# Softmax scaling of the graph attention layer moved from GpSimd to VectorE, with re-sorted instruction orders

## The edit

The probabilities of a graph are multiplied by the reciprocal of their row sum on DVE instead of on GpSimd, in an instruction that takes the reciprocal as a scalar for each partition where the former one broadcast it along the row. Who waits for what is otherwise kept. All orders are new (START; a few of its rows are shown):

```diff
 START = dict(
-    exp=(40.84, 45.2, 51.28, 48.19, 50.63, 61.01, 58.96, 55.3),
-    reciprocal=(41.61, 45.73, 52.31, 48.72, 51.46, 61.55, 59.59, 55.9),
-    normalise_probs=(42.23, 45.97, 52.74, 49.57, 52.26, 62.71, 59.82, 56.73),
-    product=(43.75, 46.85, 53.57, 50.02, 52.74, 63.19, 60.38, 57.21),
+    exp=(42.29, 46.36, 51.65, 48.82, 52.03, 62.17, 59.68, 56.14),
+    reciprocal=(42.82, 47.1, 52.18, 49.58, 52.99, 62.74, 60.2, 56.66),
+    normalise_probs=(43.0, 47.47, 52.81, 50.04, 53.75, 63.11, 60.58, 57.03),
+    product=(43.41, 47.81, 53.23, 50.38, 54.09, 63.91, 61.05, 57.64),
...
-    ah=(50.27, 52.4, 59.99, 56.87, 63.97, 69.26, 65.95, 63.59),
+    ah=(51.97, 53.43, 60.72, 58.66, 67.29, 70.0, 66.95, 64.03),
...
-    conv3=(75.94, 77.02, 80.58, 81.26, 84.22, 83.42, 82.34, 83.9),
-    residual3=(77.79, 78.13, 82.35, 82.01, 85.05, 84.24, 83.09, 84.61),
+    conv3=(71.89, 77.76, 81.32, 82.72, 84.95, 84.15, 83.08, 84.62),
+    residual3=(77.39, 82.43, 83.81, 83.47, 85.78, 84.98, 84.48, 85.34),
...
-            def normalise_probs(q):
-                s, g = divmod(q, PAIR)
-                pool.wait_ge(s_recip, nth("reciprocal", q))
-                nc.gpsimd.tensor_tensor(probs[s][:, g, :], probs[s][:, g, :],
-                                        rowsum[s][:, g:g + 1].broadcast_to([P, N]), ALU.mult).then_inc(s_probs, 1)
...
+            def normalise_probs(q):
+                s, g = divmod(q, PAIR)
+                dve.wait_ge(s_recip, nth("reciprocal", q))
+                nc.vector.tensor_scalar(probs[s][:, g, :], probs[s][:, g, :], rowsum[s][:, g:g + 1], None,
+                                        ALU.mult).then_inc(s_probs, 1)
```

More of the change, by code:

```diff
@@ L6 @@
 START = dict(
[L7 to L73, removed]
@@ L74 @@
-    exp=(40.84, 45.2, 51.28, 48.19, 50.63, 61.01, 58.96, 55.3),
-    reciprocal=(41.61, 45.73, 52.31, 48.72, 51.46, 61.55, 59.59, 55.9),
-    normalise_probs=(42.23, 45.97, 52.74, 49.57, 52.26, 62.71, 59.82, 56.73),
-    product=(43.75, 46.85, 53.57, 50.02, 52.74, 63.19, 60.38, 57.21),
-    elu_exp=(44.57, 47.92, 54.37, 51.01, 55.03, 64.55, 61.39, 58.66),
-    elu_relu=(45.08, 48.39, 54.79, 51.53, 56.28, 64.97, 61.81, 59.17),
-    residual2=(45.79, 48.84, 55.24, 51.98, 58.3, 66.21, 62.26, 59.65),
@@ L81 @@
[L81 to L85, removed]
-    ah=(50.27, 52.4, 59.99, 56.87, 63.97, 69.26, 65.95, 63.59),
-    ah_out=(53.6, 53.34, 60.74, 59.84, 67.33, 70.03, 66.71, 64.81),
-    ah_lo=(54.24, 53.84, 61.24, 60.93, 68.32, 70.44, 67.2, 65.9),
@@ L89 @@
[L89 to L99, removed]
@@ L100 @@
-    support3_out=(None, None, None, None, 83.73, 82.66, None, None),
-    conv3=(75.94, 77.02, 80.58, 81.26, 84.22, 83.42, 82.34, 83.9),
-    residual3=(77.79, 78.13, 82.35, 82.01, 85.05, 84.24, 83.09, 84.61),
-    store=(177.79, 178.13, 182.35, 182.01, 185.05, 184.24, 183.09, 184.61),
+    keep_warm=(6.3, 8.18, 10.05, 12.22),
+    heads_hi=(10.74,),
+    heads_lo=(11.41,),
+    gcn_hi=(21.25,),
+    gcn_lo=(26.21, 26.89),
+    att_cols=(19.17,),
+    att_hi=(21.76,),
+    att_lo=(29.75, 22.48),
@@ new lines @@
+    conv1_w_hi=(26.78,),
+    conv1_w_lo=(36.77, 29.06),
+    conv2_w_hi=(37.93,),
+    conv2_w_lo=(54.68, 40.74),
+    conv3_w_hi=(22.78,),
+    conv3_w_lo=(32.45, 23.49),
+    bias_less_one=(21.53,),
+    stats0=(3.06, 5.02, 9.07, 8.75, 9.93, 9.62, 12.73, 13.87),
+    variance0=(3.51, 5.65, 9.52, 9.38, 10.38, 10.48, 13.18, 14.32),
+    scale0=(3.77, 5.91),
+    normalise0=(5.34, 6.77, 10.79, 11.1, 12.1, 12.42, 17.08, 17.4),
+    scale0p=(None, 9.78, 10.84, 14.58),
+    transpose0g=(5.8, 7.23),
@@ new lines @@
+    relu0g=(6.28, 7.72),
+    project0g=(7.4, 8.84),
+    project_out=(10.03, 16.39, 18.05, 26.07),
+    transform=(10.9, 17.51, 21.8, 27.1),
+    transform_out=(12.09, 18.75, 23.3, 28.28),
+    to_nodes=(12.74, 19.41, 28.42, 30.67),
+    nodes_out=(14.48, 20.77, 30.65, 32.97),
+    scores=(13.57, 19.8, 24.76, 28.93),
+    mask_scores0=(15.76, 21.15, 26.12, 31.75),
+    tanh0=(17.1, 23.78, 28.76, 33.44),
+    mask_scores1=(17.71, 22.87, 27.25, 30.23),
+    tanh1=(19.83, 24.73, 29.71, 31.53),
+    attend=(20.94, 25.84, 31.3, 34.56),
@@ new lines @@
+    attend_out=(22.29, 27.29, 32.47, 35.72),
+    back=(22.94, 27.94, 33.2, 36.45),
+    residual0=(24.0, 25.04, 28.8, 29.14, 34.19, 34.53, 37.35, 38.28),
+    degrees=(18.84, 15.1, 15.43, 24.72),
+    lap_a=(19.33, 16.33, 33.14, 25.21),
+    adj_mask=(20.59, 39.0, 16.89, 33.99),
+    lap_b=(28.38, 15.64, 31.76, 30.5),
+    lap_c=(31.19, 36.2, 37.46, 43.16),
+    transpose0=(None, 11.56, 13.13, 18.07),
+    relu0=(None, 12.56, 13.88, 19.23),
+    relu0_lo=(None, 13.28, 14.51, 22.28),
+    project=(None, 14.55, 16.07, 23.34),
@@ new lines @@
+    normalise1=(24.46, 25.5, 29.48, 33.47, 35.45, 35.2, 38.02, 39.46),
+    square1=(25.67, 34.65, 31.13, 37.53, 37.13, 41.07, 47.11, 39.84),
+    scale1=(27.58, 35.24, 34.14, 39.01, 39.95, 43.74, 47.93, 41.56),
+    transpose1=(26.78, 33.02, 33.64, 33.87, 36.22, 37.72, 42.86, 40.82),
+    relu1=(27.78, 34.39, 35.04, 36.21, 36.87, 40.82, 43.95, 43.69),
+    relu1_lo=(28.38, 34.86, 36.04, 36.62, 37.69, 42.43, 45.33, 44.81),
+    gcn=(29.86, 35.41, 38.27, 38.98, 39.99, 43.96, 48.95, 45.58),
+    gcn_out=(31.36, 36.96, 40.48, 40.09, 41.2, 45.66, 51.72, 46.7),
@@ new lines @@
+    laplacian=(32.16, 37.6, 42.08, 40.7, 42.75, 50.13, 52.31, 47.33),
+    residual1=(33.08, 38.61, 43.19, 41.59, 43.58, 51.14, 53.36, 48.49),
+    normalise2=(33.73, 39.2, 44.56, 42.17, 44.3, 52.55, 53.93, 49.0),
+    square2=(36.47, 41.78, 44.94, 42.67, 45.6, 53.27, 54.72, 49.63),
+    scale2=(38.03, 42.37, 46.98, 44.53, 46.19, 53.86, 55.5, 50.32),
+    transpose2=(34.13, 39.82, 46.3, 42.57, 44.7, 52.95, 54.33, 49.85),
+    relu2=(35.3, 40.3, 46.84, 43.07, 45.34, 53.67, 55.63, 50.38),
+    relu2_lo=(35.71, 40.87, 47.65, 43.97, 46.05, 54.19, 56.1, 50.81),
@@ new lines @@
+    wh=(36.89, 41.37, 48.12, 44.87, 46.64, 54.77, 56.92, 51.29),
+    wh_out=(39.08, 43.34, 49.27, 46.0, 47.75, 56.52, 58.08, 52.42),
+    spread=(39.7, 43.87, 49.8, 46.53, 50.02, 57.76, 58.61, 53.12),
+    z_out=(40.57, 44.48, 50.13, 47.5, 50.65, 60.55, 58.95, 55.38),
+    logits=(41.98, 45.15, 50.54, 48.3, 51.53, 61.53, 59.35, 55.83),
+    exp=(42.29, 46.36, 51.65, 48.82, 52.03, 62.17, 59.68, 56.14),
+    reciprocal=(42.82, 47.1, 52.18, 49.58, 52.99, 62.74, 60.2, 56.66),
+    normalise_probs=(43.0, 47.47, 52.81, 50.04, 53.75, 63.11, 60.58, 57.03),
@@ new lines @@
+    product=(43.41, 47.81, 53.23, 50.38, 54.09, 63.91, 61.05, 57.64),
+    elu_exp=(44.21, 48.55, 54.19, 51.39, 55.12, 64.67, 61.9, 58.44),
+    elu_relu=(46.38, 49.26, 55.5, 52.22, 57.54, 65.2, 62.32, 59.0),
+    residual2=(47.14, 49.71, 56.71, 53.03, 60.76, 66.12, 62.78, 59.53),
+    stats3=(47.98, 50.22, 57.21, 55.18, 61.2, 66.57, 63.76, 60.25),
+    variance3=(48.88, 50.73, 57.86, 56.01, 62.65, 67.02, 64.69, 61.08),
+    scale3=(49.14, 51.19, 58.12, 56.29, 62.91, 67.28, 64.95, 61.34),
+    normalise3=(50.9, 52.78, 60.06, 57.59, 65.37, 68.42, 66.29, 63.26),
@@ new lines @@
+    residual2_bias=(57.34, 79.07, 66.21, 70.49, 71.17, 69.1, 68.34, 72.56),
+    ah=(51.97, 53.43, 60.72, 58.66, 67.29, 70.0, 66.95, 64.03),
+    ah_out=(53.93, 54.45, 61.47, 59.41, 70.68, 70.94, 67.71, 65.11),
+    ah_lo=(54.52, 54.87, 61.89, 59.85, 71.1, 71.4, 68.13, 67.11),
+    conv1=(55.48, 62.37, 72.57, 68.6),
+    conv1_out=(56.88, 63.75, 73.6, 69.7),
+    conv1_hi=(57.95, 64.78, 74.83, None),
+    conv1_lo=(58.4, 65.52, 75.28, None),
+    support2=(59.83, 59.15, 66.26, 67.73, 76.32, 77.04, 74.0, 71.23),
@@ new lines @@
+    support2_out=(61.06, 60.8, 68.91, 69.18, 77.36, 78.28, 76.9, 72.53),
+    conv2=(61.5, 70.34, 78.9, 78.12),
+    conv2_out=(62.55, 71.21, 79.76, 78.88),
+    conv2_hi=(63.42, 72.16, 80.72, None),
+    conv2_lo=(64.08, 72.91, 81.15, None),
+    support3=(65.51, 64.82, 75.6, 74.56, 83.44, 82.0, 79.85, 80.44),
+    support3_out=(None, None, None, None, 84.47, 83.04, None, None),
+    conv3=(71.89, 77.76, 81.32, 82.72, 84.95, 84.15, 83.08, 84.62),
+    residual3=(77.39, 82.43, 83.81, 83.47, 85.78, 84.98, 84.48, 85.34),
@@ L104 @@
+    store=(177.39, 182.43, 183.81, 183.47, 185.78, 184.98, 184.48, 185.34),
     load_x=(0, 2, 3.5, 5),
@@ L111 @@
     load_convs=(17,),
[L112 to L115, removed]
+    support3_hi=(69.44, 65.86, 76.64, 77.62, None, None, 81.08, 83.31),
+    support3_lo=(69.85, 67.42, 77.05, 81.76, None, None, 82.09, 84.15),
+    adjT_hi=(66.78, 77.88, None, 41.47),
+    adjT_lo=(69.79, 78.37, None, 71.86),
 )
@@ L464, in _ @@
                       lap_a=inverse_degree, lap_b=laplacian_sum, lap_c=laplacian_scale,
-                      normalise_probs=normalise_probs, residual2_bias=residual2_bias),
+                      residual2_bias=residual2_bias),
                  dict(bias_less_one=bias_less_one))
@@ L784, in _ @@
                       gcn_out=gcn_out, residual1=residual1,
-                      relu2_lo=chunks_lo(2), logits=logits, reciprocal=reciprocal, elu_relu=elu_relu,
```

(1 more changed line is left out.)

## The computation

```python
h = relu(layernorm(x)); x = x + L0(h, adj)      # tanh attention with 8 heads
h = relu(layernorm(x)); x = x + L1(h, adj)      # normalised Laplacian convolution
h = relu(layernorm(x)); x = x + L2(h, adj)      # graph attention, below
h = relu(layernorm(x)); x = x + L3(h, adj)      # three graph convolutions

def L2(hidden_state, adjacent_matrix, W, a):
    Wh = hidden_state @ W
    e = leaky_relu(Wh @ a[:256] + swap(Wh @ a[256:]), 0.2)
    attention = where(adjacent_matrix > 0.5, e, -9e15)
    attention = softmax(attention, axis=1)
    return elu(attention @ Wh)
```

## Where the time went without the edit

| | before |
|---|---|
| time, median of 3 runs | 91.35 us |
| profiled execution, its own time | 92.01 us |
| span of the profiled core | 90.2 us |
| PE busy | 83.6 us (93%) |
| DVE busy | 69.0 us (77%), 214 instructions |
| ACT busy | 65.9 us (73%) |
| POOL (GpSimd) busy | 54.7 us (61%), 130 instructions |
| granted TensorE clock | 0.999 of full speed on this core |
| POOL L440, scaling of probabilities | x8, 3.5 us, 440 ns each |

### Its profile

One profiled execution on the slowest core, in us unless ns is written; L12 is line 12 of the kernel. 1 busy time (PEld: TensorE's weight loads), 2 busy tenths in 40 slices (PEclk: granted clock), 3 DMA queues, 4 the chain that ended last, 5 costly groups with the idle time before them and its releaser, 6 DMA issues.

```text
span 90.2 us, 2322 instructions; the slowest of 8 cores (88.7 to 90.2 us)
## 1 busy us (share of the span) xinstructions
PE 83.6 (93%) x798; PEld 75.9 (84%) x798; DVE 69.0 (77%) x214; ACT 65.9 (73%) x180; POOL 54.7 (61%) x130
## 2 busy tenths in 40 slices
PE   5979389999999999999999989999999999999970
PEld 5969278987988877999899978979999999999940
DVE  0244679999968998999999999989999345237680
ACT  6011555399999999996998999999995974377210
POOL 3140574305999897788788869893870960794000
PEclk9999999999999999999999999999999999999999
DMA  1998999950000000000000000000000000003055
GB/s 48 111 232 238 270 272 230 329 184 13 0 7 4 0 11 4 0 0 7 0 0 0 0 0 0 4 0 7 0 0 0 0 11 0 0 0 116 1 176 172
DMA packets 6155, 5.52 MB, mean 61 GB/s; under 512 B 640, under 2 KB 5376, under 8 KB 6144
## 3 DMA queue, kind: packets, MB, share of 16 engines
q1 hardware_dynamic: 6144, 5.38, 22.8%
HBM read 4.33 MB, written 1.05 MB: 60 GB/s over the span
## 4 chain that ended last, share of the span: by engine, by line
PE 52%; DVE 29%; DMA 8%; issue 4%; SPq 2%; ACT 1%; DVEq 0%
PE bank L795 27%; PE score_ps L795 21%; DMA x_in<-x 8%; DVE hT_r_lo L677 4%; DVE scores_sb L692 4%; DVE xn L663 4%; DVE x_res L702 3%; DVE u L712 3%; DVE x_res L718 2%; PE bank L846 2%; DVE x_out L777 1%; ACT scores_sb L534 1%; PE bank L896 1%; DVE probs L727 1%; DVE stats L635 1%
## 5 line engine op out<-in xcount | busy, mean ns | idle before, releaser
L401 POOL TENSOR_TENSOR rstd<-rstd,minus_half 128x1 f32<-128x1 f32 x16 | 9.2, 573 | 1.3
L692 DVE TENSOR_TENSOR scores_sb<-score_ps,adjT 128x1024 f32<-128x1024 f32 x8 | 9.6, 1218 | 0.4 <-issue 0.3
L534 ACT ACTIVATE scores_sb<-scores_sb 128x1024 f32<-128x1024 f32 x8 | 8.3, 1060 | 2.2 <-DVE scores_sb L692 2.1
L630 DVE BATCH_NORM_STATS2 stats<-x_in 128x6 f32<-128x256 f32 x8 | 3.2, 419 | 6.1 <-DMA x_in<-x 6.1
L795 PE MATMUL score_ps<-zeros 128*128 128x128 f32 x36 | 6.7, 346 | 1.0 <-POOL zeros L359 1.0
L795 PEld LDWEIGHTS score_ps<-zeros 128*128 128x128 f32 x36 | 6.2, 259 | 1.0 <-POOL zeros L359 1.0
L500 ACT ACTIVATE squared<-xn 128x256 f32<-128x256 f32 x16 | 6.7, 419 | 0.2 <-DVE xn L663 0.2
L663 DVE TENSOR_SCALAR xn<-x_res,sums 128x256 f32<-128x256 f32 x16 | 5.6, 360 | 0.1
L458 POOL TENSOR_TENSOR x_res<-x_res,b_sb 128x256 f32<-128x256 f32 x8 | 5.6, 730 | 0.0
L412 POOL TENSOR_TENSOR rstd<-rstd,minus_half 128x1 f32<-128x1 f32 x8 | 5.0, 625 | 0.0
L575 ACT ACTIVATE hT<-bank,columns_sb 128x256 f32<-128x256 f32 x8 | 3.8, 472 | 1.6 <-PE bank L795 1.5
(11 more groups left out here) (199 smaller groups left out, 344.0 us busy)
## 6 DMA issues: line engine op xcount, KB each, us to landing
out_x<-x_out SPq DMA_DIRECT2D x8, 128.0 KB, 1.8
x_in<-x SPq DMA_DIRECT2D x3, 256.0 KB, 6.9
W_sb<-w_conv SPq DMA_DIRECT2D x3, 256.0 KB, 6.0
adjT<-adj_t SPq DMA_DIRECT2D x4, 128.0 KB, 6.5
adj_in<-adj SPq DMA_DIRECT2D x4, 128.0 KB, 5.7
x_in<-x SPq DMA_DIRECT2D x2, 128.0 KB, 3.0
Wp_sb<-w_heads SPq DMA_DIRECT2D x1, 256.0 KB, 4.9
Wg_sb<-w_gcn SPq DMA_DIRECT2D x1, 256.0 KB, 5.3
```

The costliest lines, as they stand in the source:

```text
L401: nc.gpsimd.tensor_tensor(inv_std, inv_std, minus_half[:, 0:1], ALU.pow).then_inc(s_rstd[l], 1)
L534: nc.scalar.activation(t, t, ACT.Tanh).then_inc(s_tanh[i], 1)
L692: nc.vector.tensor_tensor(scores_sb[s % SCORE_BUFFERS][:, part(i, HALF), :].rearrange("p r (c n) -> p (r c) n", n=PN), score_ps[:, part(i, ...
```

## Timing with the edit

Slower: a run takes 1.3% more time than it did.

The changed kernel takes 92.52 us (median of 4 runs, 92.14 to 92.68) against 91.35 us; the ratio is 1.0127 with a 95% interval of 1.0101 to 1.0153. That is 1.17 us slower, where 0.45 us was forecast, and inside the range of 91.0 to 92.6. The profiled executions took 92.01 us before and 92.54 after, so a trace of the kernel before stands for a run 0.66 us above its median.

A forecast was written before the change was run, and what follows sets the result against it. The prediction took VectorE's (DVE's) list to set the time where the attention layer begins, with PE carrying the chain behind it. Its terms, +0.7 + 0.1 - 0.3 = +0.5 us, gave 91.8 us, range 91.0 to 92.6.

The forecast's parts named there:

- DVE's list sets the time in the attention layer, and four instructions there cost 0.7 us: Where the attention layer begins, DVE's list leads; the four graphs scaled by 53 us cost 4 x 0.17 = 0.7 us.
- 0.17 us for each instruction: Estimated cost of each new DVE scaling, between the reciprocal's 0.14 us and the 0.29 us of the mask with row minimum.
- The other four cost 0.1 us, as PE leads: The four later scalings come while PE leads and only in part delay what PE will need, say 0.1 us.
- A credit of 0.3 us for the shorter handover and a freer GpSimd: No handover to GpSimd and back between reciprocal and product: 0.3 us won, mostly from GpSimd's inverse deviations coming sooner.
- Nothing for the end of the kernel, and nothing for the new orders: The sum had no term for either; the last residual's planned start, 85.78 against 85.05, only pointed the same way.
- The way to the other side: Quicker handover feeds PE earlier throughout, about 0.6 us faster, 90.8 us; faster by over 0.2% had chance 0.22.

## Review

### Why the prediction had the sign and missed over half of the size

**The main cause.** VectorE's list has little room for eight more instructions, and the orders rebuilt to make room for them lose as much elsewhere. The changed kernel is 1.17 us slower (92.52 against 91.35). In the traces, counted from the first score matmul, 0.72 us are lost before PE's last long stretch begins at the last adjacency product of the fourth layer (58.00 us instead of 57.28) and 0.63 us between the last residual and the end (3.17 us instead of 2.54); the first scores come 0.16 us earlier in the profiled run (13.18 us instead of 13.34). The scaling itself is hardly in it. With it left out of both kernels they differ in their orders alone, and the new orders still lose: 58.00 us against 57.26 up to that product, 3.20 against 2.43 at the end, and in the timed runs 1.27 us over the kernel before (92.41 against 91.14) where the old orders lose 0.08 (91.35 against 91.27). So the loss of the changed kernel is that of its orders. With the scaling moved to DVE and every order kept, the kernel lost 1.13 us (92.27 against 91.14): there, 0.60 us were the eight instructions in DVE's list and 0.50 us one scaling that waited for a GpSimd instruction. The new orders avoid that wait and hide the instructions, but a loss of the same size comes in elsewhere.

**DVE's list sets the time in the attention layer, and four instructions there cost 0.7 us.** Right in direction, too large for the four. In the old lists, once no collision is in the way, the first three cost 0.30 us (PE reaches the third product at 37.80 us instead of 37.50) and all eight 0.60 (57.88 against 57.28). In the trace only three graphs are scaled by 53 us; the fourth follows at 54.56 us. The step was read from the chain of the slowest core, which lay on DVE from 35 to 53 us. In the nine microseconds in which DVE was busy for 8.77, though, PE was busy for all 9.00, and on five of the eight cores only 1.0 us of the chain from 33 to 56 us lies on DVE (12.9 to 16.8 us on the other three). On core 7 of the same profile it is on PE almost all that time and on DVE only around 51 us:

```profile
50.01 0.72 PE bank L795 x6
50.73 0.06 issue
...
51.53 0.35 DVE xn L663
51.89 0.14 issue
52.02 0.41 PE score_ps L863 x2
```

PE and DVE are close to a tie there, and a chain shows only who came last.

**0.17 us for each instruction.** The chain's pieces and the starts in the trace give 0.20 us; small.

**The other four cost 0.1 us, as PE leads.** Too small. In the old lists, with only those four on DVE, 0.41 us were lost (57.69 against 57.28). 0.39 us of this is a single scaling of 0.67 us instead of 0.28 beside GpSimd's split of a weight; this wait for the other engine was in no term. With all eight on DVE and that collision taken away, the last five still added 0.30 us (from 0.30 us at the third product to 0.60).

**A credit of 0.3 us for the shorter handover and a freer GpSimd.** This step failed. With the scaling left out of the kernel before altogether it took 91.35 us against 91.27, and it reached the last adjacency product 57.26 us behind the first score matmul instead of 57.28. Nothing could be won there, and the prediction had seen the reason: PE showed no wait for the probabilities. Without the credit its sum is +0.8 us, and 0.72 us was measured up to PE's last long stretch; that the two lie close is luck, as the 0.72 us isn't the time of these instructions.

**Nothing for the end of the kernel, and nothing for the new orders.** This step failed too. The orders were called the uncertain part and used only as a hint of direction, by their planned start of the last residual. They move two steps near the end so that the last six stores of 128 KB leave without a pause, and the end comes 3.17 us behind the last residual instead of 2.54. With those two steps put back the tail was 2.47 us; PE then lost 0.36 us to a new wait, and the kernel's time didn't fall (92.69 us).

**The way to the other side.** A quicker handover that feeds PE earlier throughout was given as the case for 90.8 us. It is excluded by the run of the kernel before without any scaling (91.35 against 91.27 us).

**The counterfactual that surprised.** Leaving the scaling out of the changed kernel gained nothing (92.41 us, where the kernel before took 91.14; the last adjacency product comes at 58.00 us from the first scores with the scaling and without). So in the new lists the 0.72 us isn't DVE's occupancy by these instructions any more, but the orders'. The traces show where it is lost instead. PE is 0.52 us late at the third score product of the first layer (11.51 us instead of 10.99), far ahead of the attention layer, after a wait of 0.37 us for a copy by ScalarE that the old order doesn't have. By the second product of the attention layer the lag is 0.19 us, by the eighth 0.39, and 0.33 more come between that one and the last adjacency product, where PE shows no wait. It isn't that the new lists are good for the old kernel either: with GpSimd scaling they took 94.43 us. No run put the first layer's order back alone, so how much of its 0.52 us reaches the end stays open, and so does the cause of the last 0.33 us.

### What to carry to other kernels

Before moving work off an engine with slack, leave that work out of the kernel once: if the time doesn't move (91.35 against 91.27 us here), its present place is free and the move has nothing to win there. Price a move with the orders kept and with them rebuilt, since here both came to the same 1.1 to 1.2 us from different parts (0.60 occupancy and 0.50 collision in the one, 0.72 of order and 0.63 of crowded stores in the other). Where all orders change, compare the times at which the busiest engine reaches points with the same steps behind it: here that put 0.52 us of loss into a layer that the change didn't mean to touch. Read the chain on more than the slowest core, and look at the spacing of the last stores in any new order.

### What the runs showed of the hardware that was not expected

A 128 x 128 f32 scaling on DVE, SBUF to SBUF with a scalar for each partition, was held while a GpSimd instruction on 128 x 256 f32 ran: it took 0.77 us instead of 0.28 (0.77 or 0.78 us on all eight cores) and ended 0.08 us behind GpSimd's (53.94 against 53.86 us). The Trainium skill, page "SBUF — State Buffer", section "SBUF: two separate sides", says that DVE in a two-port mode and GpSimd share a port pair which is "an exclusive lock, not a bandwidth split", held by whoever starts first for the whole instruction; for this scaling and for the one of 0.67 us the trace agrees. The page "VectorE: DVE Perf Modes" of the Trainium skill, section "The perf-mode tier table", lists tensor_scalar on fp32 in SBUF at twice the base rate. No run here tried the scaling in another form.

Other DVE instructions were held too. In the kernel before, one mask with its row minimum took 0.49 us instead of 0.29 beside GpSimd's scaling, on every core; with the new orders and the scaling on GpSimd, a cast of 128 x 512 took 0.81 us instead of 0.43 beside GpSimd's bias addition on 128 x 256. But not every GpSimd instruction holds DVE. In the changed kernel (core 7) one on 128 x 1 began 0.16 us ahead of a scaling and by its record ended 0.20 us behind it, and the scaling took its usual 0.28 us; here the measurement goes against the rule of the lock and decides:

```profile
47.38 0.64 POOL L401 TENSOR_TENSOR rstd<-rstd,minus_half 128x1 f32<-128x1 f32 x1
...
47.54 0.28 DVE L734 TENSOR_SCALAR probs<-probs,rowsum 128x128 f32<-128x128 f32 x1
```

Statistics on DVE that read what the instruction just ahead of them writes left a hole that an independent scaling filled for nothing: 0.56 us from start to start without it, 0.54 us with it in between.

Six stores of 128 KB whose residuals end within 2.4 us (core 7 of the changed kernel) run on the DMA engines without a pause, and the end came 3.17 us behind the last residual; with the residuals spread over 3.1 us and a pause in the middle it came 2.47 to 2.54 us behind. A seventh store, whose residual starts 1.0 us ahead of those of the six, made no difference when it was sent 3.5 us earlier (3.14 us).
